# TensorE multiplies blank rows at the start and at the hand-over, and one low half is made earlier

### Which function is being tuned?

```python
x = x + 0.5 * _L0_ffn_ref(_layernorm(x), W_in, b_in, W_gate, b_gate, W1, b1, W2, b2, W_out, b_out)
x = x + _L0_attn_ref(_layernorm(x), Wq, Wk, Wv, Wo, bo, rel_emb)
x = x + 0.5 * _L0_ffn_ref(_layernorm(x), ...same weights...)

# _L0_ffn_ref: 128 inputs, 8 experts of 512 hidden units, 2 experts per token
h = x @ W_in + b_in
probs = softmax(h @ W_gate + b_gate)          # top 2, renormalised, else 0: route
mid = relu(einsum('nd,edh->neh', h, W1) + b1)
eout = einsum('neh,ehd->ned', mid, W2) + b2
out = einsum('ne,ned->nd', route, eout) @ W_out + b_out

# _L0_attn_ref: 16 heads of width 8
scores = einsum('bhqd,bhkd->bhqk', q, k) * rel_emb[min(abs(distance), 16)]
attn = softmax(causal(scores) / sqrt(8))
ctx @ Wo + bo
```

### What does the change do?

TensorE gets extra matmuls whose results nothing reads. 36 of them (128 zero weight columns, 320 zero columns moving, from `route_pair`, which GpSimd clears first) stand ahead of the first wait for constants; 18 more stand between the hidden product and the first fold. At the hand-over 5, 4 and 4 matmuls of 512 columns into bank 7 stand behind the score halves 1, 2 and 3. On VectorE the low half t_lo of the second chunk is made ahead of the last queued projection instead of behind it.

```diff
--- before.py
+++ after.py
@@ -186,7 +186,7 @@
         s_hi, s_lo = sem("w1_hi_ready"), sem("w1_lo_ready")
         s_fold, s_hi2, s_lo2 = sem("w2_folded"), sem("w2_hi_ready"), sem("w2_lo_ready")
         s_vc = sem("vector_chain")
-        s_bf = sem("bf16_constants_ready")
+        s_bf, s_blank = sem("bf16_constants_ready"), sem("blank_ready")
         s_b2full, s_b2sum, s_b2hi, s_b2 = (sem("b2_" + n) for n in ("folded", "summed", "hi_ready", "ready"))
         s_zero, s_one = sem("zeros_ready"), sem("ones_ready")
         s_scale, s_scaled, s_ahi, s_aw = (sem("attention_" + n) for n in ("scale", "scaled", "hi", "weights_ready"))
@@ -237,6 +237,15 @@
             if reader[b] is not None:
                 pe.wait_ge(*reader[b])
 
+
+        BLANKS = (36, 18)
+        BLANKS_BEHIND = {1: 5, 2: 4, 3: 4}
+
+        def pe_blank(pe, times):
+
+            blank = route_pair[:].rearrange("p t e -> p (t e)")
+            for _ in range(times):
+                pe.matmul(bank[3][:, 0:TILES * PAIR], blank[:, 0:P], blank, start=True, stop=True)
 
         def dve_layer_norm(dve, t0, tiles, xn_ready, root_by_pool=False):
 
@@ -503,10 +512,13 @@
                 reader[4 + s] = (f["added"], q + 1)
 
             if n == 1:
+                pe.wait_ge(s_blank, 1)
+                pe_blank(pe, BLANKS[0])
                 pe.wait_ge(s_k1, 16)
                 pe.wait_ge(s_p1, 16)
                 pe_ffn_transposes(pe, n, 0)
                 pe_ffn_hidden(pe, n, 0)
+                pe_blank(pe, BLANKS[1])
                 pe_fold(pe, 0)
                 pe_ffn_gate(pe, n, 0)
                 pe_fold(pe, 1)
@@ -1225,6 +1237,10 @@
                         ins = pe.matmul(bank[j][:, far:far + BAND], QB[:, g, qs], KM[:, g, j, k1_:k1_ + BAND],
                                         start=False, stop=True, skip_group_check=True)
                 ins.then_inc(b_full[u], 1)
+                for k in range(BLANKS_BEHIND.get(i, 0)):
+                    if k == 0:
+                        wait_bank(pe, 7)
+                    pe.matmul(bank[7], ident_bf[:], t_hi[:, 0:CHUNK], start=True, stop=True)
             elif kind == "MP":
 
                 g, s = STAGES[i]
@@ -1460,8 +1476,9 @@
             dve.wait_ge(F[1]["added"], 2 * EXPERTS)
             finish(dve_layer_norm(dve, TPC, TPC, a["xn_ready"]))
             for i in BEHIND:
+                if i == BEHIND[-1]:
+                    attn_dve_input(dve, 1)
                 attn_dve_project(dve, i)
-            attn_dve_input(dve, 1)
             for i in range(EVEN, LATE):
                 attn_dve_project(dve, i)
                 if i == EVEN:
@@ -1504,7 +1521,7 @@
 
         @block.gpsimd
         def _(pool):
-            pool.memset(route_pair[:], 0.0)
+            pool.memset(route_pair[:], 0.0).then_inc(s_blank, 1)
             pool.memset(M4[:], 0.0)
 
             pool.memset(vaug[:], 0.0).then_inc(s_zero, 1)
```

### What does the profiler show before the change?

How to read it: one execution, slowest core, us unless ns; L and a number is a source line. 1 busy time by engine, 2 the same in 40 slices (tenths; PEclk the granted TensorE clock), 3 DMA queues, 4 the chain that set the end, 5 groups by cost and what they waited for, 6 DMA issues and landing times.

```text
span 281.2 us, 7639 instructions; the slowest of 8 cores (275.8 to 281.2 us)
## 1 busy us (share of the span) xinstructions
PE 250.8 (89%) x2973; PEld 188.8 (67%) x2973; DVE 226.9 (81%) x676; ACT 200.2 (71%) x376; POOL 83.4 (30%) x105
## 2 busy tenths in 40 slices
PE   0489999999999999997499978879999999999894
PEld 0174777767667766663287756746777769988794
DVE  3337899998789999997966788898878847977884
ACT  1328999978899898866566635445666789976980
POOL 6140303000006006345897933333334201400000
PEclk9999999999999999999869999997999999999999
DMA  6995000000000000000000000000000000000000
GB/s 129 192 378 181 3 3 0 2 0 2 3 0 2 3 0 2 0 3 0 0 2 3 3 0 3 2 0 2 3 2 0 2 3 2 2 1 2 21 0 21
DMA packets 3219, 6.94 MB, mean 25 GB/s; under 512 B 240, under 2 KB 1904, under 8 KB 3184
## 3 DMA queue, kind: packets, MB, share of 16 engines
q1 hardware_dynamic: 3184, 6.45, 8.4%
HBM read 6.19 MB, written 0.26 MB: 23 GB/s over the span
## 4 chain that ended last, share of the span: by engine, by line
PE 58%; DVE 24%; ACT 7%; issue 5%; DMA 4%; SPq 1%; DVEq 0%; ACTq 0%
PE PS L1272 7%; DVE mid_lo L711 6%; PE PS L480 5%; PE PS L1254 5%; PE PS L482 4%; PE PS L481 4%; DMA stage_km<-w 4%; PE PS L497 4%; PE PS L499 4%; PE PS L500 4%; PE PS L1257 4%; PE PS L327 3%; PE PS L1222 3%; ACT shared L604 3%; DVE X L721 3%
## 5 line engine op out<-in xcount | busy, mean ns | idle before, releaser
L604 ACT ACTIVATE shared<-PS,par 128x512 f32<-128x512 f32 (+1 forms) x128 | 72.6, 596 | 8.5 <-PE PS L482 6.3
L711 DVE TENSOR_TENSOR mid_lo<-shared,mid_hi 128x512 bf16<-128x512 f32 (+1 forms) x96 | 69.7, 732 | 11.0 <-ACT mid_hi L607 4.7
L1300 ACT ACTIVATE PT<-PS 128x512 f32<-128x512 f32 x80 | 45.2, 596 | 34.4 <-PE PS L1257 20.8
L497 PE MATMUL PS<-weights,mid_hi 128*128 128x128 bf16 x384 | 66.0, 219 | 0.8 <-DVE X L721 0.8
L500 PE MATMUL PS<-weights,mid_lo 128*128 128x128 bf16 x384 | 65.9, 219 | 0.0
L499 PE MATMUL PS<-weights,mid_hi 128*128 128x128 bf16 x384 | 65.9, 219 | 0.0
L607 ACT ACTIVATE mid_hi<-PS,par 128x512 bf16<-128x512 f32 x64 | 46.6, 728 | 0.0
L480 PE MATMUL PS<-t_hi,weights 128*128 128x512 bf16 (+1 forms) x128 | 42.2, 330 | 2.6 <-ACT shared L604 1.9
L481 PE MATMUL PS<-t_lo,weights 128*128 128x512 bf16 (+1 forms) x128 | 42.0, 328 | 0.0
L482 PE MATMUL PS<-t_hi,weights 128*128 128x512 bf16 (+1 forms) x128 | 42.0, 328 | 0.0
L497 PEld LDWEIGHTS PS<-weights,mid_hi 128*128 128x128 bf16 x384 | 37.6, 98 | 3.1 <-DVE X L721 1.0
(11 more groups left out here) (165 smaller groups left out, 456.8 us busy)
## 6 DMA issues: line engine op xcount, KB each, us to landing
stage_km<-w SPq DMA_DIRECT2D x8, 512.0 KB, 13.5
par<-p SPq DMA_DIRECT2D x1, 904.5 KB, 12.8
X<-x SPq DMA_DIRECT2D x2, 256.0 KB, 8.3
c<-k SPq DMA_DIRECT2D x1, 297.0 KB, 5.7
out<-X SPq DMA_DIRECT2D x2, 128.0 KB, 1.9
par<-p SPq DMA_DIRECT2D x1, 236.5 KB, 6.1
```

Source lines behind the costliest of these rows:

```text
L497: pe.matmul(o, m_h, w2_hi[:, e, ht, :], start=(ht == 0 and t == 0), stop=False, skip_group_check=True)
L604: act.activation(units_of(n, c, q, ht, ht + 1)[:, 0, :], bank[ht][:, 0:width], ACT.Relu, bias=b1[:, HT * e + ht:HT * e + ht + 1]).then_inc ...
L711: dve.tensor_tensor(lo, units, hi, ALU.subtract).then_inc(f["lo_dve"], 1)
L1300: act.activation(PT[:, i % RING, :, :], bank[4 + i % 2].rearrange("p (j q) -> p j q", j=4), ACT.Exp).then_inc(a["exp_done"], 1)
```

### How fast was the old version?

| what | value |
|---|---|
| time, median of 3 runs | 281.75 us |
| the profiled execution | 283.0 us, span of its slowest core (5) 281.2 us |
| spans of cores 0 to 7 | 278.9, 275.8, 278.0, 278.5, 277.6, 281.2, 279.9, 276.3 us |
| busy share, core 5 | PE 89%, DVE 81%, ACT 71%, POOL 30% |
| granted TensorE clock, core 5, 135 to 140 us and 140 to 150 us | 0.88 and 0.72 |
| the same, core 0, 135 to 140 and 140 to 145 us | 0.95 and 0.71 |
| first score block to the one that waits for the keys of ScalarE | core 5: 134.11 to 148.95 us; core 0: 133.86 to 147.56 us |
| POOL busy, core 5, 140 to 150 us | 9.36 us |

### What was predicted before the run?

TensorE's lower clock was taken to cost time at the start and in the attention, with a wait for t_lo at the hand-over. 3.3 + 0.6 + 1.8 = 5.7 us less gave 276.0 us, range 273.3 to 279.0.

### Faster or slower?

Change in run time: -1.6%.

| | before | after |
|---|---|---|
| time, median of 4 runs | 281.89 us (281.12 to 282.14) | 277.3 us (276.54 to 278.0) |
| ratio after / before | | 0.984, 95% interval 0.981 to 0.987 |
| a second set of runs on another chip | 282.52 us (7 runs) | 277.82 us, ratio 0.985 (0.980 to 0.990) |
| the profiled execution, and the span of its slowest core | 283.0 us, 281.2 us (core 5) | 276.54 us, 274.8 us (core 2) |

4.6 us less.

The account below looks back on a forecast made before the run.

Parts of the forecast that it names:

- 3.3 us for the start: Start, slowest core: folds, gate, bias and first up products at full clock gain about 3.3 us before another core binds.
- 0.6 for the earlier low half t_lo: Hand-over: t_lo is made one projection (0.66 us) sooner and the product waiting for it is on the chain: 0.6 us.
- 1.8 for the clock in the attention: Attention after the first score halves: without some 6 us at half clock, a later score block comes 1.8 us sooner.
- an early core loses up to 0.5 us: Start: an early core such as 1 waits for the second batch of blanks, gains nothing, perhaps loses 0.5 us.
- the 0.8 us for the first up products: Start, core 5: the first up products run at half speed until 22.6 us; full clock takes off 0.8 us.
- The 3.0 us ahead of them: Core 5, first fold to first up product: folds, gate and bias take about half, 3.0 off 6.0 us.
- the 3.8 forecast for it: Start, core 5: 3.0 us before the first up product plus 0.8 us off the first up products, 3.8 us.
- the transfer does not move: Start: the w2 transfer, awaited on core 5 until 15.15 us, keeps its time.
- waits of about 1.0, 0.8 and 1.3 us: Attention's start: the blanks behind the first score halves fit into TensorE waits of these sizes.
- The way to the slower side: Start: clock stays low during 36 blanks, transposes wait until some 11 us, folds are delayed: 283.5 us; slower had 0.05.

### Why was the prediction right in direction and range, and too high in its sum?

281.75 to 276.0 us was forecast, 5.7 us less; measured were 281.89 to 277.3, 4.6 us less. The forecast added 3.3 us for the start, 0.6 for the earlier low half t_lo, and 1.8 for the clock in the attention. Blanks are the added matmuls whose results nothing reads; w2 is the weight that the first folds wait for; the up product is the first product of an expert; the last add is VectorE's last addition of the first FFN.

- **The main cause: at the start TensorE no longer runs at half clock on the cores whose w2 comes late.** Forecast 3.3 us, measured about 2.5. With all blanks of the start taken out the kernel stood at 0.9936 of the time before; with them at 0.984 and 0.985. From the first fold to the first up product there were 6.0 us before on each of the four cores that waited for w2; after, 3.1 to 3.7 on all eight. That an early core loses up to 0.5 us was met (core 1's last add: 116.77 to 117.22). The Trainium skill, "TensorE: Matmul & The Clock Gate", Part 1, says that the throttled state is the default and that activity releases it; the folds of 2.08 us behind a wait and 1.05 us behind blanks agree.
- **The step of this term that failed is the 0.8 us for the first up products.** They ran at half clock until 22.6 us on core 5, and the forecast counted the whole of that time as won. The 3.0 us ahead of them came (2.9 on core 5); the 0.8 did not: from the first up product to the last add the eight cores took 101.3 us on average before and 101.4 after. On core 5 after, ScalarE waited 0.73 us for VectorE and 0.41 for a later piece of w1, and TensorE 1.1 us for ScalarE, where it had not waited before. So from the first fold to the last add a late core's 107.4 us became 104.7 (averages), 2.8 us less and not 3.8.
- **That core 5's last add moved by 3.75 us (122.27 to 118.52), as the 3.8 forecast for it, is luck.** 2.0 of it lie behind the start of the first fold; 1.8 come from the fold starting sooner, as w2 had landed by 13.4 us in this execution and at 15.15 in that of before. The forecast said that the transfer does not move. That the blanks moved it isn't shown: in other executions with both batches a core still waited for w2 until 14.1 to 14.5 us.
- **It is the second batch that matters, and this the prediction did not see.** It spoke of a clock that must be up when w2 arrives, without pricing the batches apart. With the 36 ahead of the first step alone the kernel took 280.87 us, 0.9936 again: the core that waited 3.1 us for w2 ran its fold at 2.08 us. The 18 alone were not run.
- **The size was read off one execution.** The sum took what core 5 would gain, from an execution of 283.0 us, off a median of 281.75. Between the two profiled executions core 5 gained 7.0 us (1.8 of them the earlier transfer), the slowest core 6.4, but the median 4.6. That in the usual run the slowest core starts less late, and that a part of its gain only makes another the slowest, is likely but not shown.
- **The early t_lo: 0.6 us was forecast, 0.22 came directly.** The step that failed is that the even-key product, released 0.66 us sooner, passes all of it on: the first score block came 4.78 us behind the first even projection instead of 5.00. VectorE's key copies moved into the time in which GpSimd still writes keys, and one of the four took 785 instead of 342 ns. With two heads of GpSimd's key copies moved to later it was 347 again and the first score block came 0.44 us sooner, 4.34 behind the first even projection. The Trainium skill, "SBUF — State Buffer", section "Who interferes with whom", says that a `tensor_scalar` in a two-port mode and a GpSimd instruction exclude each other for a whole instruction; one copy stretched by 0.44 us, the one under way while GpSimd's last copy ran to 129.06 us, and three untouched agree.
- **The clock at the attention's start: 1.8 us was forecast; on core 5 it was 2.1, in the time some 1.2 to 1.5.** Without the blanks behind the score halves the kernel took 279.66 us, and the granted clock was 0.56 from 135 to 140 us on its slowest core. The fall costs between 0.8 and 2.3 us by core (13.5 to 15.0 us against 12.7 from the first score block to the one that waits for ScalarE's keys). The forecast took it at core 5's size. It also named waits of about 1.0, 0.8 and 1.3 us as those that the blanks fill: the first two were filled, but the third group filled one of 0.56 us, and of the 1.26 us behind it 1.13 stayed. The mechanism held: the granted clock stayed at 1.00 through 130 to 145 us.
- **The way to the slower side did not come about.** 36 blanks at 0.27 us each would have taken 9.7 us; in the profiled executions they took 6.4 to 7.9 (18 of the same size later took 2.61, 0.15 each), so the clock rose among them, and on core 5 the transposes began at 8.22 us (8.53 before), not at 11.

Not settled: whether the early t_lo also earns by keeping the clock up. With t_lo made behind the last queued projection again the time was 279.05 us, 0.9883 (0.985 to 0.992), and on two of eight cores the clock fell in the longer wait, which cost each of them 1.1 us up to the block that waits for ScalarE's keys; but the interval overlaps that of the whole change. Also open is what decides about the second fall of the clock, 0.9 us, between 180 and 195 us, which the forecast did not have: it was there on 6 of 8 cores before, on 3 and on 5 in the two profiled executions after.

### What carries over to other kernels?

Where TensorE waits for a transfer before work that sets the end, blank matmuls in the wait itself can pay (about 2.5 us here, with both batches); those ahead of an earlier step alone gained nothing once the wait was 3 us. What they give reaches only as far as the next engine's limit: here, by core 5's trace, waits of ScalarE, one of them for a later piece of w1, took back what the first up products won. They delay every core whose data is early, so look at all cores: what counts is the one with the latest data, and a gain read from the slowest core of one execution should be checked against the median and the second-slowest core before it goes into a sum. When an operation is moved earlier, see what its followers will now overlap with on VectorE and GpSimd.

### What did the runs show of the hardware that was not expected?

- The clock fell without any long wait. On core 5 before, the waits from 135 to 140.2 us were 0.92, 0.78, 0.56 and 1.26 us (TensorE's timeline, then windows: busy us of each engine, granted clock), and the half clock followed:

```profile
136.29 0.23 PE L1219 MATMUL PS<-neg_bf,ident_bf 128*128 128x128 bf16 x1 [0.92 <-DVE mxp L1387]
...
137.58 0.23 PE L1219 MATMUL PS<-neg_bf,ident_bf 128*128 128x128 bf16 x1 [0.78 <-DVE mxp L1387]
...
138.64 0.23 PE L1236 MATMUL PS<-QF,ident_bf 128*128 128x128 bf16 x1 [0.56 <-POOL M L1336]
```

```profile
135.00:140.00 5.00, 1.66 (x14) 0.74 (x12) 4.89 (x20) 2.62 (x5) 4.76 (x8) 0.88 0.00 0
140.00:145.00 5.00, 4.82 (x32) 4.05 (x34) 3.79 (x18) 2.90 (x5) 4.68 (x4) 0.50 0.01 3
```

  With the first three of these waits filled it stayed up.
- Blanks don't always hold it. On core 3 in the second set of runs of the change the 18 blanks took 4.22 us instead of 2.61, and the granted clock was 0.64 from 10 to 13 us (TensorE's timeline):

```profile
10.96 4.22 PE L248 MATMUL PS<-route_pair 128*128 128x320 bf16 x18
15.02 1.08 PE L336 MATMUL PS<-par,stage_km 128*128 128x128 f32 x8
```

  The fold still ran at full clock, but 0.8 to 1.9 us later than on the other cores, and that core was the slowest of its execution with 276.0 us.
- Up products that start sooner are partly waited away. With w2 early and 36 blanks alone, core 1 began them at 14.07 us, 2.3 us ahead of the same core with both batches, and made its last add at 117.11, 0.1 ahead; it waited 2.6 us for a later piece of w1 on ScalarE and 1.8 us for one of w2.
